# The turns of two attention stages written out instead of looped

### What does this kernel compute?

```python
# graph attention, 8 heads of 128, for each of the 16 graphs
feat_proj = (feats @ fc_w + fc_b).reshape(bs, n, HEADS, dim).transpose(0, 2, 1, 3)
logits = feat_proj @ q_w + q_b + swapaxes(feat_proj @ k_w + k_b, -1, -2)
attn = softmax(leaky_relu(logits + (1.0 - adj_mat[:, None]) * NEG, 0.01), axis=-1)
out = sigmoid(concat_heads(attn @ feat_proj) @ fp_w + fp_b + feats)
...
# x + experts (routed feed-forward), then x + graph convolution
...
# causal attention: 4 heads of 32, 4 query experts for each head
q = einsum('bnsd,neod->bneso', sx, wq); k = einsum('bnsd,nod->bnso', sx, wk); v = ...
att = softmax(einsum('bnesd,bntd->bnest', q, k) * d ** 0.5 + causal, axis=-1)
qkv = einsum('bnest,bntd->bnesd', att, v)
gs = softmax(einsum('bnsf,nef->bnse', out, gate_w) + gate_b, axis=-1)
mixed = einsum('bnsed,bnse->bnsd', qkv, gs)
# + residual, layer norm, fc1, relu, fc2, layer norm, a last gate over the heads
```

### What was edited?

The loops over turns on ScalarE, TensorE and VectorE in graph attention become Python loops, so that every turn has instructions of its own and every wait a constant. The same is done for the four engines that share `run_turns` in attention; the DMA queue's loops (SyncE) and GpSimd's in graph attention stay. A memset of one column that stood ahead of every masked maximum on VectorE, and its tile, are taken out.

```diff
@@ graph attention, ScalarE
-            with act.Fori(1, B - 1) as b:
+            for b in range(1, B - 1):
                 turn(b)
@@ graph attention, TensorE
-            with pe.Fori(1, B - 1) as b:
+            for b in range(1, B - 1):
                 turn(b)
@@ graph attention, VectorE
-            with dve.Fori(1, B - 2) as b:
+            for b in range(1, B - 2):
                 chain.turn(start, b - 1, turns_links)
                 turn(b)
@@ attention, run_turns
-        with eng.Fori(0, (B - 2) // 2) as pair:
-            for s in range(2):
-                b = pair * 2 + s + 1
-                if begins:
-                    begins(b)
-                side_use.turn([n + (b - 1) * each for n, each in zip(before, TURN_USES)], MID)
-                if chain:
-                    chain.turn(start, b - 1, links)
-                turn(MID, b, 1 - s)
-                assert side_use.used == TURN_USES
+        for b in range(1, B - 1):
+            if begins:
+                begins(b)
+            side_use.turn([n + (b - 1) * each for n, each in zip(before, TURN_USES)], MID)
+            if chain:
+                chain.turn(start, b - 1, links)
+            turn(MID, b, b % 2)
+            assert side_use.used == TURN_USES
@@ attention, VectorE, job "max"
                     if sc in MASKED_BY_VECTOR:
-                        nc.vector.memset(max_spot[:, MAX_JOBS.index(job):MAX_JOBS.index(job) + 1], 0.0)
                         nc.vector.tensor_tensor_reduce(out=ps[:, 0:width], in0=ps[:, 0:width],
                                                        in1=mask_wide[:, N - width:N], scale=1.0, scalar=-3e38,
```

More of the change, by code:

```diff
@@ L1584, in attention_layer @@
     mask_wide = sb("mask_wide", [P, N], BF16)
-    max_spot = sb("max_spot", [P, len(MAX_JOBS)])
     neg_part = sb("neg_part", [P, T, 2, NH * NX], F16)
@@ L1698, in run_turns @@
             start = chain.k
-        with eng.Fori(0, (B - 2) // 2) as pair:
-            for s in range(2):
-                b = pair * 2 + s + 1
-                if begins:
-                    begins(b)
-                side_use.turn([n + (b - 1) * each for n, each in zip(before, TURN_USES)], MID)
-                if chain:
-                    chain.turn(start, b - 1, links)
-                turn(MID, b, 1 - s)
-                assert side_use.used == TURN_USES
-                if chain:
-                    assert chain.k == links, chain.k
+        for b in range(1, B - 1):
[6 more added lines that the diff above has]
+            assert side_use.used == TURN_USES
+            if chain:
+                assert chain.k == links, chain.k
         if begins:
```

### What does the profiler show before the change?

How to read it: one execution, slowest core, us unless ns; L and a number is a source line. 1 busy time by engine, 2 the same in 40 slices (tenths; PEclk the granted TensorE clock), 3 DMA queues, 4 the chain that set the end, 5 groups by cost and what they waited for, 6 DMA issues and landing times.

```text
span 2354.6 us, 45233 instructions
## 1 busy us (share of the span) xinstructions
PE 2045.1 (87%) x13299; PEld 1298.3 (55%) x13363; DVE 1644.2 (70%) x4989; ACT 1186.2 (50%) x2764; POOL 547.4 (23%) x542
## 2 busy tenths in 40 slices
PE   6999999999955299556699999999999999999982
PEld 5888888888845177333334444444444444444431
DVE  4888888888876100387457878878777887777753
ACT  4666666666622144244244555555554555555541
POOL 0000000000027600375101322322322322223223
PEclk9999999999975599777788999999999999999985
DMA  3223222323121322110111101111101111101100
GB/s 123 95 80 92 79 94 72 103 65 109 41 90 44 106 89 77 46 32 20 34 35 35 31 15 40 40 35 39 34 20 33 40 35 40 37 12 37 40 1 9
DMA packets 86129, 123.44 MB, mean 52 GB/s; under 512 B 22997, under 2 KB 47705, under 8 KB 85977
## 3 DMA queue, kind: packets, MB, share of 16 engines
q1 hardware_dynamic: 80728, 107.85, 16.0%
q0 software_dynamic: 5248, 13.64, 1.9%
HBM read 70.32 MB, written 19.14 MB: 38 GB/s over the span
## 4 chain that ended last, share of the span: by engine, by line
PE 20%; issue 17%; DVE 8%; POOL 6%; ACT 1%; POOLq 0%; DVEq 0%; ACTq 0%
PE banks L1976 4%; PE banks L1980 3%; PE banks L1959 3%; PE banks L2016 2%; POOL r L1844 2%; DVE a_top L2145 2%; PE banks L2040 2%; PE banks L2045 2%; POOL mixw L1835 1%; PE banks L1962 1%; PE banks L2001 1%; DVE a_y L2196 1%; POOL a_yc L1846 1%; PE banks L2034 1%; POOL a_yc L1845 1%
## 5 line engine op out<-in xcount | busy, mean ns | idle before, releaser
L1876 ACT ACTIVATE a_prob<-banks,exp_scale 128x512 f32<-128x512 f32 x640 | 425.9, 686 | 423.7 <-PE banks L1959 290.5
L459 PEld LDWEIGHTS banks<-value,weight 128*128 128x128 f32 x4096 | 470.5, 192 | 32.3 <-issue 30.8
L459 PE MATMUL banks<-value,weight 128*128 (+1 forms) x4096 | 478.2, 276 | 1.4 <-ACT value L335 1.3
L2139 DVE CUSTOM_DVE_ANT_0 banks<-banks,mask_wide 128x512 f32<-128x512 f32 (+1 forms) x512 | 310.8, 641 | 87.8 <-issue 85.6
L557 DVE SCALAR_TENSOR_TENSOR weight<-q_row,k_steep,adjT 128x512 f32<-128x512 f32 x512 | 350.2, 746 | 14.8 <-issue 9.4
L2016 PE MATMUL banks<-k,q 96*128 96x512 f16 (+3 forms) x1024 | 255.6, 310 | 20.0 <-DVE a_top L2139 5.7
L1959 PE MATMUL banks<-q,k 98*128 98x512 f16 x640 | 249.8, 392 | 15.7 <-issue 13.7
L344 ACT ACTIVATE head_share<-banks,rden 128x128 f32<-128x128 f32 x512 | 146.0, 368 | 177.4 <-DVE rden L568 177.3
L1976 PE MATMUL banks<-a_prob,a_v 128*32 128x512 f32 x1280 | 186.0, 655 | 4.3 <-DVE att L2162 2.2
L2016 PEld LDWEIGHTS banks<-k,q 96*128 96x128 f16 x1024 | 89.5, 100 | 168.0 <-DVE a_top L2139 64.5
L1844 POOL TENSOR_TENSOR r<-s,neg_half 128x16 f32<-128x16 f32 x32 | 93.0, 2905 | 381.8 <-DVE s L2089 381.8
(11 more groups left out here) (310 smaller groups left out, 3508.9 us busy)
## 6 DMA issues: line engine op xcount, KB each, us to landing
q_row<-q_spread SPq DMA_DIRECT2D x128, 256.0 KB, 3.9
room<-in_adj_dram SPq DMA_DIRECT2D x16, 1024.0 KB, 5.9
q<-q_hi SPq DMA_DIRECT2D x128, 128.0 KB, 2.3
q<-q_lo SPq DMA_DIRECT2D x64, 128.0 KB, 2.3
expert_in<-zero SPq DMA_DIRECT2D x8, 640.0 KB, 6.3
rows<-expert_in SPq DMA_DIRECT2D x8, 640.0 KB, 4.0
expert_out<-y POOLq DMA_DIRECT2D x8, 640.0 KB, 3.2
x_all<-in_x_dram SPq DMA_DIRECT2D x16, 256.0 KB, 2.9
```

Source lines behind the costliest of these rows:

```text
L459: m = nc.tensor.matmul(bank_o[h % 2][:, it // 2, it % 2, :], weight[:, h % 2, jt, it * P:(it + 1) * P], value[:, b % 2, jt, h, :], start=( ...
L1876: nc.scalar.activation(prob[:, prob_slot(par, g), n, :], score_bank(g, n), ACT.Exp, scale=exp_scale[:, 0:1]).then_inc(prob_ready, 1)
L2139: nc.vector.tensor_tensor_reduce(out=ps[:, 0:width], in0=ps[:, 0:width], in1=mask_wide[:, N - width:N], scale=1.0, scalar=-3e38, op0=ALU.a ...
```

### How long did it take before?

| what | us |
| --- | --- |
| median of 3 executions | 2369.81 (2355.83 to 2376.6) |
| the profiled execution | 2356.32 |
| its span | 2354.6 |
| TensorE busy in the span | 2045.1 (87%) |
| VectorE busy | 1644.2 (70%) |
| ScalarE busy | 1186.2 (50%) |
| GpSimd busy | 547.4 (23%) |

### Faster or slower?

About level: a run takes 0.38% less time than it did.

| what | before | after |
| --- | --- | --- |
| median, us (20 executions each) | 2366.7 (2353.07 to 2384.11) | 2355.6 (2346.41 to 2363.2) |
| ratio, with its 95% interval | | 0.9962 [0.9946, 0.9977] |
| span of the profiled execution, us | 2354.6 | 2350.6 |
| TensorE busy, us | 2045.1 (87%) | 2055.1 (87%) |
| VectorE busy, us | 1644.2 (70%) | 1641.7 (70%) |

The kernel is 11.1 us faster in the median, 0.4%, where 31 us had been forecast. The two profiled executions lie closer together, 4.0 us in the span.

The account below looks back on a forecast made before the run. The prediction took TensorE as the limit, full in graph attention and not quite full in attention; 16, 9 and 6 us made 31 us off 2369.81, so 2339 us, with a range of 2308 to 2368 us.

Parts of the forecast that it names:

- graph attention gains next to nothing: Graph attention: TensorE is busy for the whole 40 us stretch at clock 1.00, so writing turns out gains zero.
- its rival, code fetched in straight line: Attention: fetching straight code stops TensorE 2.28 us in each of 28 turns, costing 64 us; slower by over 1%: 0.07.
- The first term: Attention, jump back of the loop over pairs: scores wait 2.28 us once a pair; removing all 7 saves 16 us.
- The second term: Attention, memset ahead of each masked maximum on VectorE: TensorE's weight loads wait for 29% of the maxima; saves 9 us.
- The third term: Attention, other TensorE idle time, 23 us in 7 pairs: a quarter is waits with counts worked out in registers; 6 us.

### Why was the prediction wrong?

The forecast was 31 us less, from three terms, and 11.1 us came. A turn is below the stretch of attention from one start of the first feed-forward product (fc1) to the next, one graph each; 13 such turns of a profiled execution are counted, 911.22 us before and 905.16 after. A short turn takes 68 us, a long one over 70.

It was right that graph attention gains next to nothing, since TensorE is full there: its looped turns went from 39.75 to 39.62 us, 1.5 us in all. It was right that no other stop replaces the jump: its rival, code fetched in straight line stopping TensorE as the jump does, would have made 2403 us, and after the change the trace has no wait of TensorE's matmuls in 840 us of attention that nothing explains.

The first term, 16 us, is the step that failed. It took the 2.28 us stop at each jump back of the loop over pairs of turns off the time and left the clock as it was. It also counted seven jumps where the trace has six stops, 13.7 us. The stops did go. But 5 of 13 turns take 71.6 to 72.4 us, and these 21.4 us above the short ones are nearly what 7 long turns had cost before, 25.5 us. Before, 14.0 us of that were idle time, the stops, and 11.5 us were longer busy time of TensorE; after, 1.4 us are idle and 20.0 busy. The main cause of the small outcome is TensorE's granted clock, which gave some 8.5 us back: four of the five long turns run at a mean of 0.91, a short one mostly at 0.97, with equal instructions and idle time, and the same eight matmuls take 1.94 us behind a fall and 1.06 where none came. The fifth runs at 0.95 and also waits 1.8 us for a DMA.

That the number of long turns hangs on a turn's length was shown by adding work, in one profiled execution of each kernel. With 0.27 us more of matmuls in each turn one of 13 was long, and the kernel took 2333.07 us, 0.9881 of the kernel before where the change has 0.9962; with the same work at another place none was (0.993), and with 0.53 us six were (0.9966). What makes the clock fall was tested by widening the small products at which the half-clock stretches begin, from 16 and 4 columns to 128: all 13 turns then run at 1.00, though the wider products cost more than that saved (1.0011 of the kernel before). They also made a turn 2 us longer, so that the thin products alone bring the fall on is likely but not shown free of a turn's length. What the fall is timed against stays open.

The Trainium skill, "TensorE: Matmul & The Clock Gate", Part 1, "What's actually happening", says that the throttled clock is the default and that recent activity releases it. The trace agrees in that other work at the same place, the wider products, held 1.00; but TensorE was not idle ahead of the fall, it was busy for 3.47 of 3.60 us, at its end with the small products, and was granted 0.53 right behind them. The same section of the Trainium skill says that the monitor of activity is free-running and not reset by the kernel. A clock that falls in one turn and not in the next at the same instruction fits this; no run here shows the monitor itself.

The second term, 9 us for the memset ahead of each masked maximum, was nothing. VectorE's maxima stand 0.65 us apart with it and without it, and with the memset put back alone the kernel took 0.9958 of the kernel before, against 0.9962. The weight loads that wait for these maxima did wait 9 us less in 800 after the change (45.0 us before, 36.2 after), but with the memset put back they waited 36.6, so the memset was not what had held them. The third term, 6 us for counts worked out in registers, was too large: by all that the change removed a short turn fell from 68.13 to 68.00 us, 1.7 us in 13 turns.

The Trainium skill, "Runtime: NRT & Kernel Launch", section "Instruction fetch mechanics", says that straight code is fetched ahead while a taken branch to code outside what is fetched stalls. The trace agrees: 2.28 us at each jump back before, none after; that the stop is a fetch, no row shows. With the loop put back on TensorE alone the jump made two stops in a pair, 1.9 and 1.3 us, and the kernel took 2386.01 us, 1% more than before; its 13 turns grew by 16.0 us of idle and 14.3 us of busy time against the change, so what a jump costs is not read from its own stop alone.

What stays open: the medians differ by 11.1 us and the two profiled executions by 4.0. The profiled execution of before, 2356.32 us, lies 10 us under its median, and longer ones were not profiled. Executions that took longer did run at a lower mean clock: of the change the shortest took 2346.41 us at 0.902 and the longest 2363.2 at 0.895, and of 21 of the kernel before on another occasion the two took 2356.65 at 0.909 and 2373.82 at 0.899. Whether more of their turns were long was not tried.

### What carries over to other kernels?

Where a loop of equal turns is bound by TensorE, cut the trace by one instruction that comes once in a turn and list the lengths of all turns with the granted clock of each: two lengths for the same work, with a longer busy time in one, point to the clock, and then a stop that is removed need not come off the time. Thin stretches of small products on TensorE are worth a look even where they take little time themselves; to place them among wide ones was not tried here, and to widen them cost more than it saved. Before a small gain or loss is put down to an edit, try the same kernel with a few tenths of a microsecond added to a turn; if that moves the time by more than the edit did, as it did here, the measured time does not tell what the edit itself is worth.

### What was not expected of the hardware?

- Work added to TensorE made the kernel faster: with 0.27 us more in each of 16 turns it took 0.9881 of the kernel before, without it 0.9962.
- The clock's fall depends on more than the instructions before it. The same gates at the same place in two neighbouring turns were followed by a granted clock of 0.53 and of 1.00.
- A memset of one column between two masked maxima on VectorE cost nothing: 0.65 us from maximum to maximum in both kernels.
- Not every matmul can be widened for free: eight gates took 1.16 us at 128 columns and 1.06 at 16, but eight picked sums, whose moving operand is a strided part of the identity, 1.92 us at 128 columns and 1.03 at 4. That the stride makes the difference was not tested.
